# Feed-forward, second row tile: normalized ahead of the first mask, rows turned two items sooner, ten more identity turns in the first split

**Profiler page.** How to read it: one execution, slowest core, us unless ns; L and a number is a source line. 1 busy time by engine, 2 the same in 40 slices (tenths; PEclk the granted TensorE clock), 3 DMA queues, 4 the chain that set the end, 5 groups by cost and what they waited for, 6 DMA issues and landing times.

```text
span 428.2 us, 5970 instructions; the slowest of 8 cores (424.6 to 428.2 us)
## 1 busy us (share of the span) xinstructions
PE 401.5 (94%) x2124; PEld 145.2 (34%) x2124; DVE 337.0 (79%) x663; ACT 212.4 (50%) x369; POOL 244.9 (57%) x124
## 2 busy tenths in 40 slices
PE   1989999999999999999999999999979499999996
PEld 0444334334432222222222222222264254444443
DVE  2667898899889898888889888668567879797841
ACT  4464433843348677676766766898920111111100
POOL 1074385899856989989989898988820010101000
PEclk9999999999999999999999999999998699999999
DMA  7979999969985700600006000451001122223230
GB/s 215 286 203 242 255 145 308 332 224 322 350 277 155 237 4 1 182 16 2 0 7 192 0 2 0 100 147 52 23 4 24 26 49 49 51 50 75 49 75 24
DMA packets 41261, 50.90 MB, mean 119 GB/s; under 512 B 20096, under 2 KB 29968, under 8 KB 40976
## 3 DMA queue, kind: packets, MB, share of 16 engines
q1 hardware_dynamic: 36624, 33.75, 30.8%
q0 software_dynamic: 4608, 16.78, 12.4%
HBM read 29.11 MB, written 9.44 MB: 90 GB/s over the span
## 4 chain that ended last, share of the span: by engine, by line
PE 78%; DVE 10%; DMA 6%; ACT 3%; issue 2%; POOL 1%; SPq 0%; DVEq 0%; ACTq 0%
PE banks L1052 14%; PE banks L1039 13%; PE banks L145 11%; PE banks L147 10%; PE banks L146 10%; PE banks L1015 8%; DMA arena<-in_w 4%; PE banks L1058 4%; DVE maxima L938 2%; PE banks L677 2%; PE banks L646 2%; PE banks L628 2%; DVE banks L519 2%; DMA arena<-in_ctxT 2%; POOL arena L394 1%
## 5 line engine op out<-in xcount | busy, mean ns | idle before, releaser
L905 ACT ACTIVATE arena<-banks 128x512 f32<-128x512 f32 x256 | 134.8, 599 | 43.8 <-PE banks L1039 42.4
L938 DVE TENSOR_REDUCE maxima<-banks 128x1 f32<-128x512 f32 x144 | 93.3, 686 | 17.4 <-PE banks L1015 16.7
L1039 PE MATMUL banks<-Q_stack,K_stack 98*128 98x512 f16 x256 | 84.1, 382 | 0.6 <-DMA Q_stack<-shift 0.4
L519 DVE CUSTOM_DVE_ANT_0 banks<-banks,arena 128x512 f32<-128x512 f32 x112 | 73.9, 722 | 5.8 <-PE banks L677 5.8
L1052 PE MATMUL banks<-arena,V 128*32 128x512 f32 x512 | 69.0, 604 | 0.6 <-ACT arena L891 0.6
L1208 POOL TENSOR_TENSOR V<-V,arena 128x512 f32<-128x512 f32 x4 | 5.1, 1266 | 100.3 <-PE banks L147 100.3
L856 POOL TENSOR_TENSOR arena<-arena 128x1536 f32<-128x1536 f32 (+1 forms) x16 | 50.9, 3179 | 17.9 <-ACT arena L905 17.9
L1015 PE MATMUL banks<-K_stack,Q_stack 97*128 97x512 f16 x144 | 55.2, 383 | 1.9 <-DVE maxima L938 1.0
L956 DVE TENSOR_TENSOR banks<-banks,arena 128x512 f32<-128x512 f32 (+1 forms) x59 | 48.2, 818 | 9.9 <-ACT arena L905 9.6
L1039 PEld LDWEIGHTS banks<-Q_stack,K_stack 98*128 98x128 f16 x256 | 22.6, 97 | 88.0 <-ACT arena L905 70.2
L861 POOL TENSOR_TENSOR arena<-arena 128x1536 f32<-128x1536 f32 (+1 forms) x16 | 50.9, 3180 | 2.3
(11 more groups left out here) (139 smaller groups left out, 519.3 us busy)
## 6 DMA issues: line engine op xcount, KB each, us to landing
arena<-in_w POOLq DMA_DIRECT2D x16, 512.0 KB, 11.4
w_spilled<-arena POOLq DMA_DIRECT2D x16, 512.0 KB, 9.1
K_stack<-w_spilled SPq DMA_DIRECT2D x6, 1024.0 KB, 9.7
arena<-in_ctxT SPq DMA_DIRECT2D x8, 512.0 KB, 7.6
K_stack<-arena SPq DMA_DIRECT2D x32, 128.0 KB, 7.5
K_stack<-V SPq DMA_DIRECT2D x16, 128.0 KB, 7.0
arena<-w_spilled SPq DMA_DIRECT2D x2, 1024.0 KB, 13.4
arena<-in_WkT SPq DMA_DIRECT2D x2, 512.0 KB, 5.7
```

Of the source, the lines that this page charges most:

```text
L519: dve.tensor_tensor_reduce(out=bank, in0=bank, in1=mask_b[:, c * N:(c + 1) * N], scale=1.0, scalar=LOWEST, op0=ALU.add, op1=ALU.max, accum ...
L905: act.activation(probs[u % 2, jj][:, h, :], banks[:, score_bank(SCORES * u + q), :], ACT.Exp).then_inc(exp_done, 1)
L938: dve.tensor_reduce(maxima[:, g, column:column + 1], bank, AX_X, ALU.max).then_inc(slot_free, 1)
L1039: pe.matmul(banks[:, score_bank(n), :], K[0:ROWS, h, j // ST, g, j % ST * P:(j % ST + 1) * P], Q[0:ROWS, g, h, :], start=True, stop=True). ...
```

**Timings so far.**

| what | value |
|---|---|
| time, median of 3 runs | 431.11 us (431.06 to 431.54) |
| profiled execution: its own time, its span | 430.39 us, 428.2 us (core 3, the slowest; cores 424.6 to 428.2) |
| busy in the span: TensorE, VectorE, ScalarE, GpSimd | 94%, 79%, 50%, 57% |
| chain that ended last, by engine | PE 78%, DVE 10%, DMA 6% |
| mean granted TensorE clock, core 3 | 0.991 |
| DMA transpose, from issue to landing, median | 3.1 us |

**Task.**

```python
x = x + tanh(g_xattn[0]) * attention(layernorm(x), ctx, ctx, mask, ...)
h = layernorm(x)
lr = h @ m1                                     # controller, 64 wide
mask_logits = einsum('bl,lxy->bxy', lr, m2) + mb
quant_mask = argmax(mask_logits, axis=-1)       # one unit of 64 per block
mid = einsum('ai,aji->aj', h, w1p[j, quant_mask])
res = einsum('ai,aij->aj', relu(mid), w2p[j, quant_mask]) + b2
x = x + tanh(g_ffn[0]) * res
```

**Modification.** The second row tile (s = 1) leaves the common schedule. Its square root, on ScalarE, and its normalization, on VectorE, stand in front of the first item's mask, not behind the items 0 and 1. TensorE turns its rows behind the first product of item 1, not at the end of item 2. ScalarE splits the turned rows behind item 0 and the controller's product behind item 2; VectorE takes the low parts behind the mask of item 1 and behind the activations of item 2. The controller product of the tile stays in item 3. The tiles s = 2 and 3 keep their places. Apart from that, TensorE makes ten more identity turns, with an unused result, behind the turn of the first tile's rows.

```diff
@@ -1115,7 +1115,7 @@
     TURNS, LAST = 4, ITEMS - 1
 
 
-    DEN_BANK, WARM_TURNS = [0] + [5] * (ST - 1), 34
+    DEN_BANK, WARM_TURNS, SPLIT_TURNS = [0] + [5] * (ST - 1), 34, 10
     HEADS_BANK = [PREP_BANK, 4] + [PREP_BANK] * (ST - 2)
     def sb(name, shape, dt):
         return ctx.enter_context(nc.sbuf_tensor(name, shape, dt))
@@ -1236,11 +1236,16 @@
         root(0)
         xT_hi(0)
         lr_hi(0)
+        root(1)
         for u in range(ITEMS):
             s, q = divmod(u, QT)
             if u < LAST:
                 high(u)
-            if s + 1 < ST:
+            if u == 0:
+                xT_hi(1)
+            if u == 2:
+                lr_hi(1)
+            if 0 < s < ST - 1:
                 if q == 1:
                     root(s + 1)
                 if q == 2:
@@ -1354,11 +1359,15 @@
         dve.wait_ge(zeros_ready, 3)
         lr_lo(0)
         statistics(1)
+        norm(1)
         mask(0)
         for u in range(ITEMS):
             s, q = divmod(u, QT)
             activations(u)
-            if q == 3 and s + 1 < ST:
+
+            if u == 2:
+                lr_lo(1)
+            if q == 3 and 0 < s < ST - 1:
                 lr_lo(s + 1)
             if u == 0:
                 low(u)
@@ -1366,11 +1375,13 @@
                 dve.tensor_scalar(b2_g[:], b2_f[:], gate[:, 1, 1:2], None, ALU.mult).then_inc(b2_ready, 1)
             if u + 1 < ITEMS:
                 mask(u + 1)
+            if u == 0:
+                xT_lo(1)
             if 0 < u < LAST:
                 low(u)
             finish(u - BEHIND)
-            if s + 1 < ST:
-                if q == 0 and s > 0:
+            if 0 < s < ST - 1:
+                if q == 0:
                     residual(s + 1)
                     statistics(s + 1)
                 if q == 1:
@@ -1469,6 +1480,8 @@
         for n in range(WARM_TURNS):
             pe.transpose(banks[:, Y_BANK, 0:P], ident[:], ident[:])
         turn_rows(0)
+        for n in range(SPLIT_TURNS):
+            pe.transpose(banks[:, Y_BANK, 0:P], ident[:], ident[:])
         pe.wait_ge(m1_ready, 1)
         controller(0)
         pe.wait_ge(before["w_loaded"], 16 * 8)
@@ -1482,6 +1495,8 @@
             s, q = divmod(u, QT)
             if u > 0:
                 first(u)
+            if u == 1:
+                turn_rows(1)
             if q == 3 and s + 1 < ST:
                 controller(s + 1)
             elif u + 1 < ITEMS:
@@ -1491,7 +1506,7 @@
             if s + 1 < ST:
                 if q == 0 and s > 0:
                     turn_heads(s + 1)
-                if q == 2:
+                if q == 2 and s > 0:
                     turn_rows(s + 1)
                 if q == 3:
                     logits(u + 1)
```

**Forecast.** TensorE and VectorE were taken to bound the kernel in turns, VectorE becoming the limit. 431.1 less 3.5 us gave 427.6; with half the likelihood of a 1.7 us clock loss put in, 428.1 us, range 426.9 to 429.8.

**Outcome.** Change in run time: -0.88%.

The changed kernel takes 427.29 us (median of 4 runs, 427.18 to 427.48), 3.8 us less than the 431.09 us of the kernel before beside it: a ratio of 0.9912, 95% interval 0.9899 to 0.9925. The profiled execution took 427.26 us, with a span of 425.0 us on its slowest core, core 0.

The account below looks back on a forecast made before the run.

Parts of the forecast that it names:

- 0.5 us set aside for lost clock: Allowance raising 427.6 to 428.1 us, for TensorE's new waits perhaps lowering the clock at the third tile's controller, costing 1.7.
- that half clock: TensorE, behind its 5.6 us stop before the second tile's normalization, ran at half clock for a while; no separate cost given.
- VectorE is the limit, so most of TensorE's lead is lost.: Second tile's logits about 6.6 us sooner; VectorE's unchanged work from 323 to 366 us shrinks the gain to 3.5 us.
- The sum of the waits: VectorE loses waits of 1.13, 0.78 and 1.85 us, 3.76 in all, and gains 0.27 for the square root.
- The ten identity turns: Fill a 1.5 us gap, should spare half clock at 320.6 to 324.05; little gain, as the first mask awaits the normalization.
- The clock behind the new waits: TensorE's new waits, 1 to 3 us each, may lower the clock; at the third tile's controller this costs 1.7 us.
- the way that was feared to bring no gain: New short stops keep TensorE at half clock through the second tile, two or three stretches at 1.7 us, ending near 432.

**Why the prediction was right, and where its reasons were off.**

The prediction was 428.1 us: 3.5 us of gain, less 0.5 us set aside for lost clock. The kernel took 427.29 us, 3.8 us less than before.

**Main cause.** In the kernel before, the second tile came late on TensorE, and that cost twice: VectorE then waited for that tile's logits, 1.85 us, and TensorE ran at half clock behind its stop of 5.6 to 5.8 us. With the rows normalized, turned and split earlier, VectorE works from the first mask to the third tile's controller without a wait for TensorE; its waits for ScalarE, 0.70 and 0.86 us, stay. Counted from the first tile's controller product, the feed-forward took 106.8 to 108.2 us before, by core, and 104.5 to 104.6 us on every core after. With nothing changed but the stop filled by 46 identity turns it took 106.5 to 106.6 us on every core. So up to 1.6 us of the up to 3.7 us is the half clock, and about 2.1 us is the late place of the second tile's normalization, turn and splits. The prediction named that half clock but gave it no price of its own; its cost was part of VectorE's waits. The row that it pointed at, with a clock of 0.71, is the stop itself; in the 5.2 us behind it the clock was 0.66 on that core.

**VectorE is the limit, so most of TensorE's lead is lost.** This step held. TensorE reached the second tile's logits 6.7 us sooner after the first controller product (339.44 - 320.48 against 345.72 - 320.03; forecast 6.6), and the third tile's controller 3.6 us sooner (forecast 3.5), since it waits 1.72 us there for VectorE. From there to the end nothing changed, 61.5 to 61.6 us before and after, as forecast. With 2.78 us of turns added on TensorE in item 3, nothing moved; with three row maxima added on VectorE in item 5, the end came 1.65 to 1.7 us later on seven cores.

**The sum of the waits.** The size held for the cores that end last, and one of its parts was not what it seemed. The prediction took away VectorE's waits of 1.13, 0.78 and 1.85 us and added 0.27, as core 3 had them. On core 0 of the same execution they were 0, 1.77 and 1.85, and both cores ended at 108.1 to 108.2 us. The half clock at the first product, which only core 3 had, made its first mask 1.1 us later; then its half clock behind the stop was shorter (mean clock 0.66 over the 5.2 us behind the turn, 0.50 on core 0), and VectorE waited 0.78 and not 1.77 us for item 3's product. So the 1.13 us was no loss of its own, and that the sum fits core 3 as well as core 0 is in part luck. Cores 2, 4 and 6 waited about 0.5 us for that product and gained 2.2 us, 1.3 us less than the sum; since the slowest core sets the time, that does not show in it.

**The ten identity turns.** That they give little held. The changed kernel without them ends at 104.5 to 104.6 us too; alone on the kernel before they leave the end at 106.9 to 108.4. But the reason given, that they spare a half clock at the first product which the new order then hides, was not what happened: behind the same wait of 1.50 us the half clock came on one core of eight in the kernel before, and on none of the sixteen cores of two more kernels without these turns, the changed kernel without them and the kernel before with its stop filled.

**The clock behind the new waits.** This step failed. The prediction expected new waits of TensorE of 1 to 3 us each and held it as likely as not that they lower the clock at the third tile's controller, for 1.7 us. Half of that would be 0.85 us, and the 0.5 us that it set aside is 0.3 of it, so the chance and the sum do not agree. The waits were 0.79, 0.90, 1.20 and 1.72 us, the clock stayed at 1.00 on all eight cores, and the cost was nothing. That is 0.5 us of the 0.8 us between forecast and time. The same result answers the way that was feared to bring no gain, half clock through the whole second tile. The danger was real only with a longer wait: when VectorE got three more maxima, TensorE waited 2.87 us, the clock fell behind it on all eight cores, and one core ended 1.05 us later than the others. The remaining 0.3 us is less than the spread of the kernel before (430.04 to 431.54).

**One part alone.** The early normalization without the earlier turn and splits did not gain (ratio 1.0005, interval 0.9972 to 1.0039): the stop moved to the controller product, 5.95 us, and the feed-forward took 108.9 to 109.8 us. The first step of the tile's preparation needs the later ones. Which of those are needed, the turn or the splits, no run shows.

**What to carry to other kernels.**

When a stop on one engine is taken away, look for the engine that becomes the limit, and count its own waits in that stretch: their sum, not the stop, is the gain (here 5.6 us of stop, 3.6 us of gain on the slowest cores). Move a whole chain of preparation, not its first link, or the stop only moves along. And read such a stretch on several cores before a clock loss is booked: here one core of eight had a loss of 1.1 us at the first mask that the others had not, and that the end did not show.

**What the runs showed of the hardware.**

In the kernel before, behind the same stop of 5.74 us, core 0 ran at a mean clock of 0.56 and core 2 at 0.75 over the same 5.2 us: the half clock, 1.2 GHz, ended at different times. The Trainium skill, TensorE: Matmul & The Clock Gate, section "Part 1: The HAM clock gate", says that the chip judges activity on a beat of its own that a kernel does not start, so that the change of rate falls differently from run to run. The trace fits that, from core to core: item 4's mask lay between 24.93 and 26.33 us, and at 24.72 to 24.73 once the stop was filled. A wait of 1.50 us ahead of the first controller product was followed by half clock on core 3 of the kernel before, and on none of the other 23 cores read with that wait.

Identity turns kept the clock up: with 46 of them in the stop, the stretch from 17.5 to 22.7 us behind the first controller product ran at 1.00 on every core, where it had 0.54 to 0.81 in the kernel before.

In the kernel with three more row maxima on VectorE, with no wait between them, these started 0.60 us apart (349.12, then 349.72, and the next other operation at 351.51), where an operation that waits for the maximum in front of it starts 0.72 us behind it, so the missing wait saved 0.12 us each. The Trainium skill, VectorE: DVE Perf Modes, section "The DRAIN you can't avoid", says that leaving out the semaphores between such operations saves nothing, as measured on eight copies, and also that an operation which is not held starts earlier. This trace fits the second, and for these maxima the measurement decides.
